# Graph network layer on one core: order of Pool's work, a quarter of x transposed on chip, second bias in two half-height products

## What was changed

Pool no longer issues the fetch of sources between its scaling and the rounding of hid, but behind the rounding. Every fourth group's transposed x is no longer loaded: TensorE transposes the group's `xs` into `xt_ps`, two groups ahead, and ScalarE and VectorE read it there. The second bias, one product of all 128 rows for each of four column blocks of 256, becomes two products of 512 columns, one on the upper and one on the lower 64 partitions; both stages use it.

```diff
+TURN = 4
-        b2parts, b2high = sb("b2parts", [P, D], F32R), sb("b2high", [P, D], F32R)
+        b2parts, b2high = sb("b2parts", [P, 2, D], F32R), sb("b2high", [P, D], F32R)
...
+        def from_host(g):
+            return g % TURN != TURN - 1
+        def copy_of(g):
+            return g - (g + 1) // TURN
...
             def load_node(s):
-                if s >= NT:
-                    sp.wait_ge(n_low, s - NT + 1)
-                sp.dma_start(xtt[:, s % NT, :, :], xt[s]).then_inc(n_xt[s % NT], 16)
+                if from_host(s):
+                    c = copy_of(s)
+                    if c >= NT:
+                        sp.wait_ge(n_low, group_of(c - NT) + 1)
+                    sp.dma_start(xtt[:, c % NT, :, :], xt[c]).then_inc(n_xt[c % NT], 16)
...
-                if g < ET:
-                    fetch_source(g)
                 if g < NG:
                     pool.wait_ge(n_relu, KD * (g + 1))
                     if g >= 2:
                         pool.wait_ge(n_layer2, g - 1)
                     pool.tensor_copy(hh[:, g % 2, :, :], hid[:, g % 2, :, :]).then_inc(n_hh, 1)
                 if g < ET:
+                    fetch_source(g)
                     find_dst(g)
...
         def layer2(n):
             parts = [(v, w, k) for k in range(KD) for v, w in ((hh, w2h), (hh, w2l), (hl, w2h))]
+            for half in range(2):
+                rows = slice(half * P // 2, (half + 1) * P // 2)
+                nc.tensor.matmul(out_ps[:, 2 * half:2 * half + 2, :], ones[rows, :], b2parts[rows, :, :],
+                                 start=True, stop=False, skip_group_check=True)
             for j in range(J):
-                nc.tensor.matmul(out_ps[:, j, :], ones[:], b2parts[:], start=True, stop=False)
                 for at, (v, w, k) in enumerate(parts):
                     done = nc.tensor.matmul(out_ps[:, j, :], v[:, n, k, j * P:(j + 1) * P], w[:, k, :],
-                                            start=False, stop=(at == len(parts) - 1))
+                                            start=False, stop=(at == len(parts) - 1 and j % 2 == 1),
+                                            skip_group_check=True)
...
-            for g in range(NG + 1):
-                if g < NG:
+            for g in range(-1, NG + 1):
+                t = g + 2
+                if 0 <= t < NG and not from_host(t):
+                    pe.wait_ge(n_x[t % NX], 16 * (t // NX + 1))
+                    if t >= TURN:
+                        pe.wait_ge(n_low, t - TURN + 1)
+                    transposes(xt_ps, xs, t % NX).then_inc(n_turned, 1)
+                if 0 <= g < NG:
                     pe.wait_ge(n_low, g + 1)
...
             def round_x(t):
-                act.wait_ge(n_xt[t % NT], 16 * (t // NT + 1))
+                if from_host(t):
+                    act.wait_ge(n_xt[copy_of(t) % NT], 16 * (copy_of(t) // NT + 1))
+                else:
+                    act.wait_ge(n_turned, turned_here(t))
...
-                nc.scalar.copy(xth[:, t % 3, :, :], xtt[:, t % NT, :, :]).then_inc(n_high, 1)
+                columns = xtt[:, copy_of(t) % NT, :, :] if from_host(t) else xt_ps[:]
+                nc.scalar.copy(xth[:, t % 3, :, :], columns).then_inc(n_high, 1)
...
-                    dve.tensor_tensor(xtl[:, j % 2, :, :], xtt[:, j % NT, :, :], xth[:, j % 3, :, :].bitcast(F32),
+                    columns = xtt[:, copy_of(j) % NT, :, :] if from_host(j) else xt_ps[:]
+                    dve.tensor_tensor(xtl[:, j % 2, :, :], columns, xth[:, j % 3, :, :].bitcast(F32),
                                       ALU.subtract).then_inc(n_low, 1)
```

More of the change, by code:

```diff
@@ L118, in gnn_kernel @@
         n_sent = [sem(f"n_sent{n}") for n in range(NV)]
-        n_high, n_low, n_layer1, n_relu, n_hh, n_hl, n_layer2, n_msg = (
-            sem(n) for n in ("n_high", "n_low", "n_layer1", "n_relu", "n_hh", "n_hl", "n_layer2", "n_msg"))
+        n_turned, n_high, n_low, n_layer1, n_relu, n_hh, n_hl, n_layer2, n_msg = (
+            sem(n) for n in ("n_turned", "n_high", "n_low", "n_layer1", "n_relu", "n_hh", "n_hl", "n_layer2", "n_msg"))
         n_y, n_stats, n_mv, n_std, n_rstd, n_shift, n_norm_a, n_norm_p = (
@@ L145, in uses, with group_of, turned_here @@
             return len(range(slot, n, slots))
+        def from_host(g):
+            return g % TURN != TURN - 1
+        def copy_of(g):
+            return g - (g + 1) // TURN
+        def group_of(c):
+            return c + c // (TURN - 1)
+        def turned_here(g):
+            return (g + 1) // TURN
         @block.sync
@@ L546, in _ @@
             dve.tensor_copy(w2h[:], w2f[:])
-            dve.tensor_copy(b2parts[:], b2zero[:])
+            for half in range(2):
+                dve.tensor_copy(b2parts[:, half, :], b2zero[:])
             then(dve.tensor_copy(b2high[:], b2row[:]))
-            dve.tensor_copy(b2parts[0:1, :], b2row[0:1, :])
-            dve.tensor_tensor(b2parts[32:33, :], b2row[32:33, :], b2high[32:33, :].bitcast(F32), ALU.subtract)
+            for half in range(2):
+                for at in (0, 64):
+                    dve.tensor_copy(b2parts[at:at + 1, half, :], b2row[at:at + 1, :])
+                for at in (32, 96):
+                    dve.tensor_tensor(b2parts[at:at + 1, half, :], b2row[at:at + 1, :],
+                                      b2high[at:at + 1, :].bitcast(F32), ALU.subtract)
             dve.tensor_tensor(w1l[:], w1f[:], w1h[:].bitcast(F32), ALU.subtract)
@@ L697 @@
         "xt": _np.ascontiguousarray(
-            padded.reshape(groups, P, J, kd, P).transpose(0, 4, 3, 2, 1).reshape(groups, P, kd, rows)),
+            padded.reshape(groups, P, J, kd, P).transpose(0, 4, 3, 2, 1).reshape(groups, P, kd, rows)[
+                [g for g in range(groups) if g % TURN != TURN - 1]]),
         "src": listed(_np.asarray(inputs["src"]), n),
```

## What the kernel has to compute

```python
def mlp(h):
    return relu(h @ w1 + b1) @ w2 + b2
msgs = mlp(x[dst])                       # x: 100000 x 256 f32, 25000 edges
agg = segment_sum(msgs, src, 100000)
y = x + mlp(x + agg)
out = (y - mean(y)) / sqrt(var(y) + 1e-5)    # per row
```

## Where the time went without the edit

| | |
|---|---|
| median of 3 runs | 1953.44 us (1950.3 to 1955.87) |
| the profiled execution's own time | 1952.93 us |
| its span | 1951.1 us |
| PE busy | 1702.9 us (87%) |
| DVE busy | 1596.8 us (82%) |
| POOL busy | 1496.5 us (77%) |
| ACT busy | 1161.9 us (60%) |
| DMA, mean over the span | 283 GB/s |
| 400 to 700 us: DMA share, GB/s, PEclk | 1.00, 367, 1.00 |
| 1450 to 1900 us: DMA share, GB/s, PEclk | 0.50, 155, 0.92 |
| SyncE's queue, 400 to 1000 us, waiting for DVE before the loads of xs / xtt | 260.5 us / 147.2 us |

### One profiled run, no edit

One profiled execution on the slowest core, in us unless ns is written; L12 is line 12 of the kernel. 1 busy time (PEld: TensorE's weight loads), 2 busy tenths in 40 slices (PEclk: granted clock), 3 DMA queues, 4 the chain that ended last, 5 costly groups with the idle time before them and its releaser, 6 DMA issues. The chain is left out here.

```text
span 1951.1 us, 32019 instructions
## 1 busy us (share of the span) xinstructions
PE 1702.9 (87%) x10618; PEld 1512.0 (77%) x10618; DVE 1596.8 (82%) x3690; ACT 1161.9 (60%) x1815; POOL 1496.5 (77%) x1387
## 2 busy tenths in 40 slices
PE   0199999999999999999999999999587877878875
PEld 0078888888888888888888888888477777777764
DVE  7878888888888888888888888888598788788784
ACT  0057676676767676767676667666355455544543
POOL 0068888888888888888888888888767777777775
PEclk9999999999999999999999999999899999989997
DMA  2079999999999999999999999997745455455531
GB/s 102 0 275 371 363 369 370 366 369 367 367 366 369 362 368 367 358 360 368 366 365 365 363 366 367 369 367 287 267 146 165 152 164 164 152 161 165 159 107 65
DMA packets 169533, 551.84 MB, mean 283 GB/s; under 512 B 31002, under 2 KB 31338, under 8 KB 169368
## 3 DMA queue, kind: packets, MB, share of 16 engines
q1 hardware_dynamic: 134872, 475.46, 67.1%
q0 software_dynamic: 34496, 74.32, 11.4%
HBM read 295.93 MB, written 256.64 MB: 283 GB/s over the span
## 5 line engine op out<-in xcount | busy, mean ns | idle before, releaser
L307 PE MATMUL out_ps<-w2h,hl 128*128 128x256 f32 x1960 | 558.0, 285 | 0.0
L307 PE MATMUL out_ps<-w2l,hh 128*128 128x256 f32 x1960 | 553.8, 283 | 0.0
L307 PE MATMUL out_ps<-w2h,hh 128*128 128x256 f32 x1960 | 551.6, 281 | 0.0
L298 PE MATMUL hid_ps<-xth,w1h 128*128 128x512 f32 x980 | 417.5, 426 | 16.9 <-DVE xtl L622 8.1
L408 ACT ACTIVATE hid<-hid_ps,b1c 128x512 f32<-128x512 f32 x392 | 270.5, 690 | 231.2 <-PE hid_ps L298 231.2
L236 POOL DMA_INDIRECT dst_idx<-in_dst_dram,edge_idx x196 | 379.6, 1937 | 31.1 <-issue 31.1
L600 DVE TENSOR_TENSOR hl<-hid,hh 128x1024 fp32r<-128x1024 f32 x196 | 240.1, 1225 | 187.5 <-POOL hh L262 187.5
L298 PE MATMUL hid_ps<-xth,w1l 128*128 128x512 f32 x980 | 391.7, 400 | 0.0
L298 PE MATMUL hid_ps<-xtl,w1h 128*128 128x512 f32 x980 | 391.1, 399 | 0.0
L307 PEld LDWEIGHTS out_ps<-w2h,hh 128*128 128x128 f32 x1960 | 369.2, 188 | 10.7
L307 PEld LDWEIGHTS out_ps<-w2l,hh 128*128 128x128 f32 x1960 | 370.6, 189 | 0.0
(11 more groups left out here) (90 smaller groups left out, 2442.1 us busy)
## 6 DMA issues: line engine op xcount, KB each, us to landing
xtt<-in_xt_dram SPq DMA_DIRECT2D x196, 512.0 KB
messages<-ms SPq DMA_DIRECT2D x196, 512.0 KB, 6.5
xs<-in_x_dram SPq DMA_DIRECT2D x195, 512.0 KB, 5.7
out_dram<-ys SPq DMA_DIRECT2D x195, 512.0 KB
sources<-xg SPq DMA_DIRECT2D x49, 512.0 KB, 8.4
xs<-sources SPq DMA_DIRECT2D x49, 512.0 KB, 3.7
same<-same_row SPq DMA_DIRECT2D x49, 256.0 KB, 3.7
xg<-in_x_dram,read_idx POOLq DMA_INDIRECT x196
```

The source lines that it names most:

```text
L298: done = nc.tensor.matmul(to[:, m, :], w[:, k, m * P:(m + 1) * P], v[:, n, k, :], start=(at == 0), stop=(at == len(parts) - 1))
L307: done = nc.tensor.matmul(out_ps[:, j, :], v[:, n, k, j * P:(j + 1) * P], w[:, k, :], start=False, stop=(at == len(parts) - 1))
```

## A guess before measuring

TensorE was taken to bound the node stage and Pool's indirect issues the edge stage. Transposes +86, order -43 and bias -45 summed to -2 us; leaning a few us lower, it predicted 1946 us, range 1915 to 1990.

## Measured

Change in run time: +0.93%.

| | before | after |
|---|---|---|
| median, us | 1951.87 (4 runs) | 1970.25 (1967.47 to 1971.34, 4 runs) |
| ratio | | 1.0093, 95% interval 1.0074 to 1.0112 |
| profiled execution: own time / span, us | 1952.93 / 1951.1 | 1969.71 / 1967.9 |
| issue of the first gather of the edge stage, us | 1380.1 | 1403.1 |
| from there to the end of the span, us | 571.0 | 564.8 |

The kernel became slower by 18 us. It lost 23 us before the edge stage; the edge stage itself took 565 to 572 us in every kernel of this study, with either bias, so nothing is explained there. (The node stage of the kernel before ran on to 1373 us, where its last product starts, and not to about 1330.)

A forecast was written before the change was run, and what follows sets the result against it.

The forecast's parts named there:

- TensorE bounds the node stage: Node stage, 196 groups: TensorE's products alone need 6.15 us of 6.45 us a group, about 0.30 us is gap.
- The fetch behind the rounding: Node stage: Pool's fetch issued after rounding hid nearly ends TensorE's wait for xtl, recovering 0.22 us a group, 43 us.
- The transposes: Node stage: eight on TensorE every fourth group, priced at the edge stage's 1.76 us, add 86 us, 0.44 us a group.
- The two half-height products: Bias in the node stage: 0.47 us in a row, but expected to overlap, saving about 0.23 us a group, 45 us.
- The spared loads of 512 KB: Node stage: no compute engine waits for a transfer and the issuing queue waits for buffers, so the saved loads give nothing.
- The edge stage gains nothing from the bias: Edge stage: set by Pool's eight indirect issues a group, so a cheaper bias there is worth nothing.
- The strongest way to the other side: Halves run in turn, bias saves nothing, transposes show in full: 1996 us, or about 1985; slower by over 0.3% given 0.38.

## Looking back

### Why the forecast of about no change was wrong

The forecast was 1946 us, a little faster, for a kernel that took 1951.9 before; 1970.25 us was measured, slower. The main cause of the slowdown is turning x on TensorE, which costs 60 us and uses up a gain of 61 us from Pool's order; the bias pair, counted as a saving, adds another 19 us. The three were measured one after the other: with the new order alone the kernel took 1890.8 us, with order and bias pair 1910.3, with all three 1970.25; and with order and turned x but the old bias 1951.3.

- *TensorE bounds the node stage, with 0.30 us of gap in 6.45 us a group.* The gap was right, the bound was not: a round of rounding, hl, ys, rstd and shift, scaling and fetch, passed between Pool and VectorE, took 6.45 us with at most 0.16 us between its pieces, and TensorE waited for its outcome. With the fetch out of the round TensorE ran with no gap at 6.16 us.
- *The fetch behind the rounding gives back 0.22 us a group, 43 us.* Right in mechanism, low in size: alone it gave 61 us, the whole gap.
- *The transposes add 0.44 us a group, 86 us.* The price came from the wrong place. Eight took 1.76 us in the edge stage, where TensorE had waited 4.06 us for a DMA before them and the granted clock was 0.50 (1.2 GHz); the row below is that stretch of the kernel before (us; busy us of PE, PEld, DVE, ACT, POOL; then granted clock, DMA share, GB/s). In the node stage at 1.00 (2.4 GHz), right behind other products, they took 0.79 us: 39 us in 49 groups.

```profile
1654.70:1658.50 3.80, 3.76 (x17) 3.76 (x18) 2.13 (x6) 0.77 (x2) 2.88 (x4) 0.50 0.35 139
```

- *What a longer group does to the other engines had no term in the sum.* It is the rest of the 60 us. With transposes Pool's rounding starts just before xtl in three groups of four, and in the two of these where xtl reads both its inputs from SBUF it takes 2.04 us; it took 1.57 with the new order alone. In one group of four TensorE then waits for VectorE, and the group takes 6.54 us; it took 6.15 where xtl took 1.19. Four groups took 25.9 us where 4 x 6.16 + 0.79 = 25.4. With the rounding moved from Pool to ScalarE xtl took 1.19 us and the kernel 22 us less (1928.95 against 1951.3 us, both with the old bias). That run also shortened Pool's issues of indirect DMAs, so how much of the 22 us is due to xtl alone is argued from the timeline and not measured.
- *The two half-height products overlap and save 0.23 us a group, 45 us.* This is the step that failed: it had the wrong sign and was the largest miss, 64 us from the forecast's term. The overlap was right: with both products on the same half the pair took 0.66 us to the next product instead of 0.42. What the sum left out is the change of height. TensorE waited 0.09 us more ahead of the pair, lost 0.19 us within it (one behind the other on the same half the two took 0.66 us, two full-height ones 0.47), and came 0.11 us later to the second product behind it: 0.40 us for the two changes against 0.24 saved. With the pair at full height all of this was gone and the kernel took 1946.3 us, 24 less. Against the old four products of 256 columns, which took a little more than the full-height pair (groups of 6.15 and 6.08 us), the half-height pair cost 0.11 us a group, 19 us in all. The Trainium skill names this cost on the page TensorEngine Tiling (Array Packing), in Key Properties: "Changing tiling mode (not just tile) drains the TensorE". The traces agree, with about 0.20 us for each change of height.
- *The spared loads of 512 KB give nothing.* Right, though the DMA share was 1.00 before: with all loads kept and the new order the same engines moved 384 GB/s instead of 367.
- *The edge stage gains nothing from the bias.* Right: 565 to 572 us in all kernels.
- *The strongest way to the other side was that the halves run one after the other.* The kernel did end on the other side, by another way: they ran together, and the changes of height cost more than that saved.

Order -61, transposes +39, waits behind them +22, bias +19: the sum is +19 us, against 18 measured. The forecast's errors (18 on the order and 47 on the transposes, both too pessimistic; 64 on the bias and 22 on the waits, both too optimistic) partly cancelled; that it was only 24 us off is luck.

### What to carry to other kernels

When a period repeats to 0.01 us and every engine in it has gaps, follow the pieces round until the circle closes. Taking a piece out of the circle is worth at most its length, and less where the next engine's floor comes first: the fetch is 1.0 us long, and taking it out gave 0.29 us a group, down to TensorE's floor. Price an added piece of work from a stretch with the same granted clock and the same neighbours. One half-height pair among full-height products did not pay here; whether a longer run of them would was not tested. The new order with the full-height pair and nothing turned was not run either; if TensorE stays the bound, the 0.07 us a group between 6.15 and 6.08 would put it at about 1877 us (an estimate: 1890.8 less 196 x 0.07).

### What the runs showed of the hardware

- VectorE and Pool hold each other up. In the changed kernel xtl with both inputs in SBUF, started 0.08 us after Pool's rounding, ended 1.08 us after that rounding's end (2.03 us in all), while xtl with one input in PSUM, started 0.07 us after a rounding, took its usual 1.19, as these rows show. The other way round, in the kernel before, the rounding started inside xtl and took 1.44 us instead of 1.03. The Trainium skill says this on the page SBUF — State Buffer, in Who interferes with whom: an instruction of VectorE with two SBUF inputs contends with one of GpSimd that reads SBUF; by that page's summary of rules, the second to issue is blocked until the first finishes. The trace agrees: all three cases end within 0.13 us of what such blocking gives.

```profile
804.96 1.03 POOL L277 CAST hh<-hid 128x1024 fp32r<-128x1024 f32 x1
805.03 1.19 DVE L658 TENSOR_TENSOR xtl<-xt_ps,xth 128x1024 fp32r<-128x1024 f32 x1
```

- Issues of indirect DMAs by Pool can also take twice as long, and their place beside VectorE goes with it. In the kernel before, from 400 to 1000 us, the fetch of sources took 1.0 us in the 92 groups where it started ahead of xtl, and the fetch of targets 1.8 to 2.0 us in all its 92, where it started inside hl or xtl. With the new order alone the fetch of sources starts inside xtl and takes 1.77 us on average, and the fetch of targets 0.94. In the changed kernel the fetch of sources took 1.88, and with the rounding on ScalarE 0.99. Why they lengthen was not tested by itself. In the changed kernel they matter: in the two groups of four with the long xtl Pool goes from the issues to scaling to rounding without a wait for another engine, so they help to set when the rounding starts.
- A DMA share of 1.00 at 367 GB/s (340 GB/s in the changed kernel still showed 0.95) left room for 384 GB/s, so here the share did not tell that the transfers were the limit.
